# More probability tiles in three parts in the later batches of a grouped cross-attention

### What is the reference?

```python
kv = jnp.concatenate([context, latents], axis=1)
q = (latents @ Wq).reshape(bsz, q_len, HEADS, HEAD_DIM).transpose(0, 2, 1, 3)
k = (kv @ Wk).reshape(bsz, kv_len, KV_HEADS, HEAD_DIM).transpose(0, 2, 1, 3)
v = (kv @ Wv).reshape(bsz, kv_len, KV_HEADS, HEAD_DIM).transpose(0, 2, 1, 3)
q = rms_norm(q, q_norm_w)
k = rms_norm(k, k_norm_w)
qg = q.reshape(bsz, KV_HEADS, groups, q_len, HEAD_DIM)
scores = jnp.einsum('bhgqd,bhkd->bhgqk', qg, k) * scale
probs = jax.nn.softmax(scores.astype(jnp.float32), axis=-1).astype(q.dtype)
out = jnp.einsum('bhgqk,bhkd->bhgqd', probs, v)
...
return out @ Wo
```

### Which lines change?

The list of whole tiles becomes one for each batch: 7 of 15 in batch 0 as before, 5 in batch 1, 3 in batches 2 and 3, so that 8, 10, 12 and 12 tiles are split. The high and low parts of the probabilities have three buffers for two. `EVENTS` now takes the first tile of each run of whole tiles, up to the last half. In ScalarE's program the copy of a finished output stands ahead of the step's exponential. Numbering and waits of split tiles follow the new lists.

```diff
@@ -66,8 +66,12 @@
     AHEAD = 20
     FIRST = -20
     LAST = (UNITS + 2) * CYCLE - AHEAD
-    FULL = [2, 3, 6, 7, 10, 11, 14]
-    HALF = [j for j in range(NJ) if j not in FULL]
+    FULL = [[2, 3, 6, 7, 10, 11, 14], [4, 5, 10, 11, 14], [6, 7, 14], [6, 7, 14]]
+    FULL = [FULL[v // KVH] for v in range(UNITS)]
+    HALF = [[j for j in range(NJ) if j not in FULL[v]] for v in range(UNITS)]
+    HALF_TILES = [NJ * p + j for p in range(HALVES) for j in HALF[p // 2]]
+    HALF_AT = {t: n for n, t in enumerate(HALF_TILES)}
+    PB = 3
     EPS = 1e-6
     D, H = sWq.shape[1:]
     G = sWk.shape[2]
@@ -187,7 +191,11 @@
     SELF_AT[-10] += [("rsqrt", 0, 0)] + [("pv sum", 1, i) for i in range(4)] + [("layernorm", 0, 0)]
     SELF_AT[-9] += [("residual", 1, 0)]
     SELF_AT[-8] += [("rsqrt", 1, 0), ("layernorm", 1, 0)]
-    EVENTS = [s for s in range(WAIT + 4, LAST) if (s - WAIT) % NJ in (2, 6, 10)]
+    EVENTS = []
+    for s in range(WAIT + 4, WAIT + NS):
+        p, j = divmod(s - WAIT, NJ)
+        if j in FULL[p // 2] and j - 1 not in FULL[p // 2] and j < NJ - 1:
+            EVENTS.append(s)
     LATER = collections.defaultdict(list)
     for t in range(TPB, SELF):
         at = EVENTS[14 * (t - TPB):14 * (t - TPB) + 14]
@@ -290,15 +296,15 @@
 
         KT_hi = sb("KT_hi", [P, NKP], F32R)
         KT_lo = sb("KT_lo", [P, NKP], F32R)
-        V_hi = [sb(f"V_hi{i}", [P, len(HALF), HD], F32R) for i in range(2)]
-        V_lo = [sb(f"V_lo{i}", [P, len(HALF), HD], F32R) for i in range(2)]
-        V_full = [sb(f"V_full{i}", [P, len(FULL), HD]) for i in range(2)]
+        V_hi = [sb(f"V_hi{i}", [P, max(map(len, HALF)), HD], F32R) for i in range(2)]
+        V_lo = [sb(f"V_lo{i}", [P, max(map(len, HALF)), HD], F32R) for i in range(2)]
+        V_full = [sb(f"V_full{i}", [P, max(map(len, FULL)), HD]) for i in range(2)]
         QT_hi = [sb(f"QT_hi{i}", [P, QW], F32R) for i in range(2)]
         QT_lo = [sb(f"QT_lo{i}", [P, QW], F32R) for i in range(2)]
         ring = sb("scores", [P, RING, QW])
         row = [ring[:, i, :] for i in range(RING)]
-        P_hi = [sb(f"P_hi{i}", [P, QW], F32R) for i in range(2)]
-        P_lo = [sb(f"P_lo{i}", [P, QW], F32R) for i in range(2)]
+        P_hi = [sb(f"P_hi{i}", [P, QW], F32R) for i in range(PB)]
+        P_lo = [sb(f"P_lo{i}", [P, QW], F32R) for i in range(PB)]
         Wkv_hi = [sb(f"Wkv_hi{i}", [P, C, 2 * HD], F32R) for i in range(2)]
         Wkv_lo = [sb(f"Wkv_lo{i}", [P, C, 2 * HD], F32R) for i in range(2)]
         Wq_hi = sb("Wq_hi", [P, C, GR * HD], F32R)
@@ -748,15 +751,15 @@
 
             def lo(t):
                 j = t % NJ
-                if j in FULL:
+                if not split_tile(t):
                     return
                 r = rows_of(j)
-                n = half_no(t)
+                n = HALF_AT[t]
                 e.wait_ge(s_p, t + 1)
-                if n >= 2:
-
-                    e.wait_ge(s_pv, half_tile(n - 2) + 1)
-                e.tensor_tensor(P_lo[n % 2][0:r, :], prob(t)[0:r, :], f(P_hi[n % 2][0:r, :]), ALU.subtract)\
+                if n >= PB:
+
+                    e.wait_ge(s_pv, HALF_TILES[n - PB] + 1)
+                e.tensor_tensor(P_lo[n % PB][0:r, :], prob(t)[0:r, :], f(P_hi[n % PB][0:r, :]), ALU.subtract)\
                     .then_inc(s_lo, 1)
 
             def add(t):
@@ -867,15 +870,15 @@
                 if j == 0 and p:
 
                     e.wait_ge(s_ot, p)
-                if j in FULL:
+                if not split_tile(t):
                     e.wait_ge(s_p, t + 1)
-                    ins = e.matmul(OT_ps[:], V_full[v % 2][0:r, FULL.index(j), :], row[t % RING][0:r, :],
+                    ins = e.matmul(OT_ps[:], V_full[v % 2][0:r, FULL[v].index(j), :], row[t % RING][0:r, :],
                                    start=first, stop=last)
                 else:
-                    i, n = HALF.index(j), half_no(t)
+                    i, n = HALF[v].index(j), HALF_AT[t]
                     e.wait_ge(s_lo, n + 1)
                     ins = three(OT_ps[:], V_hi[v % 2][0:r, i, :], V_lo[v % 2][0:r, i, :],
-                                P_hi[n % 2][0:r, :], P_lo[n % 2][0:r, :], first, last)
+                                P_hi[n % PB][0:r, :], P_lo[n % PB][0:r, :], first, last)
                 ins.then_inc(s_pv, 1)
 
             def project(v, j):
@@ -1132,12 +1135,12 @@
                 r = rows_of(j)
                 d = row[t % RING][0:r, :]
                 e.wait_ge(s_d, t + 1)
-                if j in HALF:
-                    n = half_no(t)
-                    if n >= 2:
-
-                        e.wait_ge(s_pv, half_tile(n - 2) + 1)
-                    e.activation(P_hi[n % 2][0:r, :], d, ACT.Exp)
+                if split_tile(t):
+                    n = HALF_AT[t]
+                    if n >= PB:
+
+                        e.wait_ge(s_pv, HALF_TILES[n - PB] + 1)
+                    e.activation(P_hi[n % PB][0:r, :], d, ACT.Exp)
                 e.activation(d, d, ACT.Exp).then_inc(s_p, 1)
 
             def copy_OT(p):
@@ -1267,11 +1270,11 @@
                 e.activation(dst, src, ACT.Copy).then_inc(s_wh, 1)
 
             for s in STEPS:
-                if 0 <= s - WAIT < NS:
-                    exp(s - WAIT)
                 last = s - WAIT - LAG - NJ
                 if last >= 0 and last % NJ == 0 and last // NJ < HALVES:
                     copy_OT(last // NJ)
+                if 0 <= s - WAIT < NS:
+                    exp(s - WAIT)
                 for part, t, _ in SELF_AT[s]:
                     if part == "exp":
                         self_exp(t)
```

More of the change, by code:

```diff
@@ L267, in acc_no, with split_tile, left @@
         return (NJ - 1) * p + j
[L269 to L275, removed]
+    def split_tile(t):
+        return t in HALF_AT
+    def left(kind, v, at):
+        return NJ * (2 * v - 3) + max(kind[v - 2][at]) + 1 if kind[v - 2][at] else 0
     with ExitStack() as ctx:
@@ L487, in prob @@
             return row[t % RING]
[L489 to L493, removed]
+        HALF_PAIRS = [(v, q) for v in range(UNITS) for q in range(8) if 2 * q in HALF[v]]
+        HALF_PAIR_AT = {x: n for n, x in enumerate(HALF_PAIRS)}
         def qk_products(e, qkv, prod, ds):
@@ L1121, in copy_scores @@
                     t = s - RING
-                    if t % NJ in HALF:
-                        e.wait_ge(s_lo, half_no(t) + 1)
+                    if split_tile(t):
+                        e.wait_ge(s_lo, HALF_AT[t] + 1)
                     else:
@@ L1220, in copy_keys @@
                 e.activation(nat[q // 2 % 2][0:r, at:at + k, :], src[0:r, 0:k, 0:HD], ACT.Copy).then_inc(s_kc, 1)
-                if q in HALF_PAIRS:
-                    i = HALF.index(js[0])
+                if (v, q) in HALF_PAIR_AT:
+                    i = HALF[v].index(js[0])
                     if v >= 2:
-                        e.wait_ge(s_pv, NJ * (2 * v - 3) + js[-1] + 1)
+                        e.wait_ge(s_pv, left(HALF, v, slice(i, i + k)))
                     e.activation(V_hi[v % 2][0:r, i:i + k, :], src[0:r, 0:k, HD:2 * HD], ACT.Copy).then_inc(s_vh, 1)
@@ L1492, in low_values @@
                 src = K_ps[K_AT["P", v, q] % 2][:].rearrange("p (k n) -> p k n", n=2 * HD)
-                if q in HALF_PAIRS:
-                    e.wait_ge(s_vh, half_pair_no(v, q) + 1)
-                    at = slice(HALF.index(js[0]), HALF.index(js[0]) + k)
+                if (v, q) in HALF_PAIR_AT:
+                    e.wait_ge(s_vh, HALF_PAIR_AT[v, q] + 1)
+                    at = slice(HALF[v].index(js[0]), HALF[v].index(js[0]) + k)
                     e.tensor_tensor(V_lo[v % 2][0:r, at, :], src[0:r, 0:k, HD:2 * HD], f(V_hi[v % 2][0:r, at, :]),
@@ L1499, in low_values @@
                     e.wait_ge(s_kc, pair_no(v, q) + 1)
-                    at = slice(FULL.index(js[0]), FULL.index(js[0]) + k)
+                    at = slice(FULL[v].index(js[0]), FULL[v].index(js[0]) + k)
                     if v >= 2:
-                        e.wait_ge(s_pv, NJ * (2 * v - 3) + js[-1] + 1)
+                        e.wait_ge(s_pv, left(FULL, v, at))
                     e.tensor_copy(V_full[v % 2][0:r, at, :], src[0:r, 0:k, HD:2 * HD]).then_inc(s_kr, 1)
```

### What did one profiled run look like?

The page is one execution under the profiler, slowest core; times in us unless marked ns, Lnnn a source line. Parts: engine busy times, 40 slices in busy tenths (PEclk is TensorE's granted clock), DMA queues, the critical chain, the costliest instruction groups (busy, mean ns, idle before and its releaser), DMA issues. The chain is left out here.

```text
span 2845.6 us, 46879 instructions
## 1 busy us (share of the span) xinstructions
PE 2766.7 (97%) x14860; PEld 2224.4 (78%) x14860; DVE 2144.0 (75%) x3483; ACT 1965.3 (69%) x3747; POOL 2147.4 (75%) x2163
## 2 busy tenths in 40 slices
PE   7899999999999999999999999999999999999976
PEld 5777888788888888888888888888888888888744
DVE  5578888778878878887777777777777777777755
ACT  3577777777776777776777777677777766767741
POOL 4399999888887787887777777776777777777870
PEclk9999999999999999999999999999999999999985
DMA  6755655555555544455454445545444444443212
GB/s 231 255 188 191 207 207 189 194 186 186 183 179 180 178 151 171 152 170 202 149 178 163 161 152 172 186 158 176 140 144 155 164 158 141 155 141 111 82 45 70
DMA packets 150229, 469.68 MB, mean 165 GB/s; under 512 B 15578, under 2 KB 26332, under 8 KB 149985
## 3 DMA queue, kind: packets, MB, share of 16 engines
q1 hardware_dynamic: 148232, 464.85, 48.0%
q10 hardware_dynamic: 1752, 1.84, 0.2%
HBM read 386.81 MB, written 79.82 MB: 164 GB/s over the span
## 5 line engine op out<-in xcount | busy, mean ns | idle before, releaser
L777 POOL TENSOR_TENSOR acc<-acc,scores 128x512 f32<-128x512 f32 (+1 forms) x832 | 1099.7, 1322 | 165.9 <-ACT scores L1141 136.4
L759 POOL TENSOR_TENSOR P_lo<-scores,P_hi 128x512 fp32r<-128x512 f32 x512 | 677.3, 1323 | 304.8 <-ACT scores L1141 304.8
L1464 DVE SCALAR_TENSOR_TENSOR running_max<-S_ps,rk,running_max 128x512 f32<-128x512 f32 (+1 forms) x896 | 668.8, 746 | 228.0 <-ACT scores L1127 225.3
L1127 ACT ACTIVATE scores<-S_ps,rk 128x512 f32<-128x512 f32 (+1 forms) x960 | 654.7, 682 | 260.9 <-PE S_ps L844 245.5
L1448 DVE TENSOR_TENSOR scores<-scores,Mb_ps 128x512 f32<-128x512 f32 (+1 forms) x960 | 649.0, 677 | 164.2 <-PE Mb_ps L998 164.2
L1141 ACT ACTIVATE scores<-scores 128x512 f32<-128x512 f32 (+1 forms) x960 | 596.7, 622 | 68.2 <-DVE scores L1448 67.3
L842 PE MATMUL S_ps<-QT_hi,KT_hi 128*128 128x512 f32 (+1 forms) x960 | 559.3, 583 | 6.9 <-DVE running_max L1464 4.8
L842 PE MATMUL K_ps<-Wkv_hi,kvT 128*128 128x256 f32 (+1 forms) x1664 | 470.3, 283 | 2.4 <-DVE kvT L1521 2.4
L844 PE MATMUL K_ps<-Wkv_hi,kvT 128*128 128x256 f32 (+1 forms) x1664 | 470.7, 283 | 0.0
L843 PE MATMUL K_ps<-Wkv_lo,kvT 128*128 128x256 f32 (+1 forms) x1664 | 470.0, 282 | 0.0
L872 PE MATMUL OT_ps<-scores,V_full 128*128 128x512 f32 (+1 forms) x896 | 459.2, 594 | 0.0
(11 more groups left out here) (230 smaller groups left out, 4733.3 us busy)
## 6 DMA issues: line engine op xcount, KB each, us to landing
kvT<-kvT_scratch SPq DMA_DIRECT2D x403, 512.0 KB, 3.7
Wq_hi<-weight_halves_scratch SPq DMA_DIRECT2D x48, 512.0 KB, 5.5
Wq_lo<-weight_halves_scratch SPq DMA_DIRECT2D x48, 512.0 KB, 6.5
Wo_hi<-weight_halves_scratch SPq DMA_DIRECT2D x48, 512.0 KB, 4.2
Wo_lo<-weight_halves_scratch SPq DMA_DIRECT2D x48, 512.0 KB, 5.4
kvT_scratch<-built SPq DMA_DIRECT2D x45, 512.0 KB, 3.3
xrow<-in_ctx SPq DMA_DIRECT2D x48, 256.0 KB
Wkv_hi<-weight_halves_scratch SPq DMA_DIRECT2D x24, 512.0 KB, 5.6
```

Source lines behind the costliest of these rows:

```text
L759: e.tensor_tensor(P_lo[n % 2][0:r, :], prob(t)[0:r, :], f(P_hi[n % 2][0:r, :]), ALU.subtract)\
L777: e.tensor_tensor(a[0:r, :], a[0:r, :], prob(t)[0:r, :], ALU.add).then_inc(s_acc, 1)
L1127: e.activation(row[s % RING][0:r, :], S_ps[s % 2][0:r, :], ACT.Copy, scale=rk[0:r, v % 2, j:j + 1])\
L1464: e.scalar_tensor_tensor(a, src, k, a, ALU.mult, ALU.max).then_inc(s_top, 1)
```

### How long did it take before?

| | |
|---|---|
| median of 3 runs | 2846.82 us (2845.91 to 2848.96) |
| the profiled execution | 2847.43 us, its span 2845.6 us |
| mean granted clock of TensorE | 0.982 of full speed |
| TensorE matmuls busy | 2766.7 us (97%) |
| TensorE weight loads busy | 2224.4 us (78%) |
| GpSimd busy | 2147.4 us (75%) |
| VectorE busy | 2144.0 us (75%) |
| ScalarE busy | 1965.3 us (69%) |
| DMA, mean | 165 GB/s |

### What was expected?

The prediction took TensorE to bound the kernel wherever the change acts: 160 tiles at 0.167 us save 27 us, giving 2820 us, and about 6 us of waits for low parts make it 2826 us, between 2817 and 2841 us.

### Did it help?

Run time stayed within half a per cent, down by 0.32%.

| | before | after |
|---|---|---|
| median of 7 runs | 2845.91 us (2842.64 to 2848.96) | 2836.82 us (2834.91 to 2840.13) |
| ratio to before | | 0.9968, 95% interval 0.9959 to 0.9978 |
| span of the profiled execution | 2845.6 us | 2835.5 us |

The kernel is faster by 9 us. The prediction said 2826 us, 2817 to 2841: the time is in the range, but the gain is 9 us where 20 were forecast.

The account below looks back on a forecast made before the run.

Parts of the forecast that it names:

- The price of a tile: On TensorE, a whole tile takes 0.867 us and a split tile 0.70 us, so each tile turned saves 0.167 us.
- TensorE bounds the kernel wherever the change acts: Read in the third batch, TensorE busy for a whole 640 us stretch; all 27 us from 160 tiles counted as gain.
- The prediction's sum: Batches 1 to 3: 160 tiles turned at 0.167 us each, 27 us off TensorE, which would give 2820 us.
- Waits of about 6 us in the runs of six split tiles: Where split tiles come six in a row, TensorE waits now and then for low parts, giving back about 6 us.
- The strongest rival: In six-tile runs GpSimd falls behind, ScalarE waits: 1.2 us in each of 32 halves, 38 us, about 2858 us; slower: 0.07.

### Why was the prediction half right?

**The cause, outright.** The kernel won 20.5 us in batches 2 and 3, and lost 11.5 us of it in its last three halves, where GpSimd and not TensorE sets the pace. Those halves took 89.1 us before and 100.6 us after, with GpSimd busy for 97.65 us of them. With only the last two of 32 units put back to 8 split tiles of 15, they took 89.1 us and the kernel 2828.0 us in place of 2836.8. With the full split but the low parts there cut to 8 columns, they took 76.8 us and the kernel 2816.2 us, in one run. The rest of the difference between the two profiled runs is small: batch 1 brought 1.7 us, batch 0, whose tiles stayed as they were, cost 1.3 us, and the ends gave 0.7 us, which with the 20.5 and the -11.5 makes the 10.1 us between the spans.

**The price of a tile: right.** The prediction put a split tile 0.167 us below a whole one on TensorE. Batch 2 with 64 more split tiles went from 663.8 to 652.5 us, 0.177 us a tile; the first 13 halves of batch 3, with 52 more, from 535.7 to 526.5 us, again 0.177 us. The Trainium skill (FP8 and Floating Point Precision, "TensorE Precision Notes") says that true FP32 takes four passes through the array. The trace agrees roughly: the whole tile's 0.867 us is 3.7 times the 0.233 us that one pass of the split product takes, and a split tile has three.

**"TensorE bounds the kernel wherever the change acts": the step that failed.** It was read in the middle of batch 2, where TensorE is busy for all of the time, and carried to all 160 tiles. In the last three halves K, V and Q of a next unit are gone, the last of them 9 us in, and the scores end after 53 of the 100.6 us; with them goes much of TensorE's work. Even before the change TensorE was busy there for 74 of 89 us and waited 12.6 us for low parts, GpSimd being busy for 83. For the 36 split tiles of these halves, 12 of them added, the exchange runs the other way: each added tile saves TensorE time that it doesn't need and costs GpSimd a pass 1.25 us from the next, 12 x 1.25 = 15 us on the engine that sets the pace there. Its busy time rose by 14.5 us, its idle time fell by 3.0 us, and the difference is the 11.5 us. The prediction's sum had 2 us of gain for these tiles, and the runs showed 11.5 us of loss. The granted clock of TensorE over these halves was 0.89 of full speed, for 0.95 before, each the mean of stretches at the upper of its two levels and at the lower, 0.5. It isn't what they paid for: the first of them lost 2.7 us at 1.00 in both kernels, and with the low parts cut to 8 columns, and TensorE idle for 8.4 us in place of 21.8, the clock was 1.00 throughout.

**"Waits of about 6 us in the runs of six split tiles": in the wrong place.** In batches 2 and 3 up to the last three halves, TensorE was busy for every microsecond, with GpSimd at 573 of 652 us and 463 of 526 us. The two steps between the exponential and the product, with the three buffers, cover a run of six. The strongest rival that the prediction named, 1.2 us lost in each such half, thus doesn't happen. That the time lies within the stated range owes something to luck: the 6 us were taken off for a wait that didn't come, and stood in for a part of the loss at the end, which wasn't foreseen.

**Batch 1 brought less than its share.** 32 tiles at 0.177 us are 5.7 us; it gave 1.7 us. Two halves stand out, of 44.6 us for 42.1 before, and 43.5 for 41.7. In the first of them GpSimd works with no pause over 0.1 us from 824.01 us on, and in its queue stand the low part of the output projection's weights (Wo) and, 3 us later, five small operations for the norm of K (1.3 us in all) ahead of a probability tile's low part, for which TensorE waits. The timelines of GpSimd and TensorE there, in the kernel after:

```profile
826.54 2.38 POOL L819 TENSOR_TENSOR Wo_lo<-w_stage,Wo_hi 128x1024 fp32r<-128x1024 f32 x1
828.88 1.74 POOL L762 TENSOR_TENSOR P_lo<-scores,P_hi 128x512 fp32r<-128x512 f32 x1
...
833.26 1.27 POOL L762 TENSOR_TENSOR P_lo<-scores,P_hi 128x512 fp32r<-128x512 f32 x1
```

```profile
828.92 0.50 PE L845 MATMUL S_ps<-QT_hi,KT_hi 128*128 128x512 f32 x1 [0.78 <-DVE running_max L1467]
...
834.59 0.50 PE L845 MATMUL OT_ps<-P_hi,V_hi 128*128 128x512 f32 x1 [1.43 <-POOL P_lo L762]
```

That wait is 1.43 us of the 2.5, and one for the running maximum another 0.78 us. With no added split tiles but the rest of the change, the same half took 42.4 us, with the same weights and the same small operations in the queue. So the added split tiles bring the loss; which of the queue's items is to blame wasn't tried. What lengthens the other half (0.9 us of it is a wait of TensorE for the running maximum) wasn't tried and stays open. The 1.3 us of batch 0 are explained only in part. With ScalarE's old order put back, fourteen of its halves took 588.5 us, as before the change (588.4 us) and not 589.9 us, so the new order costs about 1 us there; but that run was longer by as much in the half behind them, and its time, 2836.7 us, was that of the kernel after.

### What carries over to other kernels?

An exchange of work between two engines has a sign in each stage of the kernel: cut the trace into fill, steady state and drain, and take the sum for each with the engine that bounds it there. In a software pipeline the drain lacks the work of the next items, so the engine that was full in the middle has room, and the helper can set the pace: here one that was busy for 88% of the middle. If a parameter is per item already, give the last items their own value: here two units of 32 were worth about as much as the whole change (8.8 us and 9.1 us).

### What did the runs show of the hardware?

GpSimd's two-input pass over 128x512 floats takes 1.315 us (672 low parts of the kernel after), and VectorE's addition over as much, one input from PSUM, 0.676 us (mean of 960, 64 of them on 65 rows): a factor of 1.9. The Trainium skill (GPSIMD Engine Reference, "Engine selection") has GPSIMD about two times slower for elementwise work with two inputs, and the trace agrees. A nearly full GpSimd need not hurt: in batch 2, busy for 573 of 652 us, with its passes in runs, it cost TensorE no idle time at all, since TensorE had work of its own for every microsecond. In the last three halves, where TensorE had less, it was busy for 97.65 of 100.6 us and TensorE waited 20.8 us for it.
